# Mixture-of-experts routing in two batches, the first of them beside the last steps of the recurrence

**Profile.** The page is one execution under the profiler, slowest core; times in us unless marked ns, Lnnn a source line. Parts: engine busy times, 40 slices in busy tenths (PEclk is TensorE's granted clock), DMA queues, the critical chain, the costliest instruction groups (busy, mean ns, idle before and its releaser), DMA issues.

```text
span 751.8 us, 17134 instructions
## 1 busy us (share of the span) xinstructions
PE 651.7 (87%) x5721; PEld 530.4 (71%) x5721; DVE 567.3 (75%) x962; ACT 427.9 (57%) x1110; POOL 522.0 (69%) x428
## 2 busy tenths in 40 slices
PE   7699999999999979777788888888989899850996
PEld 5367777776776747467778787888878888740986
DVE  3567777777777734899999999999999999130674
ACT  3577777777777724545444555545555544350663
POOL 1288777877787722478898888888888888326344
PEclk9999999999999989999999999999999999955999
DMA  8122233222233490000000000000000000333331
GB/s 178 38 51 53 53 53 54 52 54 54 53 53 56 99 155 18 1 0 1 1 1 1 1 3 0 1 0 0 0 0 0 0 0 0 113 133 105 93 94 43
DMA packets 44556, 31.28 MB, mean 42 GB/s; under 512 B 14400, under 2 KB 42624, under 8 KB 44144
## 3 DMA queue, kind: packets, MB, share of 16 engines
q1 hardware_dynamic: 43024, 27.29, 17.9%
q0 software_dynamic: 1504, 3.62, 1.4%
HBM read 22.70 MB, written 8.20 MB: 41 GB/s over the span
## 4 chain that ended last, share of the span: by engine, by line
PE 41%; DVE 35%; issue 13%; POOL 3%; DVEq 2%; ACT 2%; DMA 1%; POOLq 0%; SPq 0%; ACTq 0%
DVE P L1260 10%; DVE pair L1277 9%; DVE pair L1286 8%; PE bank L409 7%; PE pair L398 5%; PE bank L386 5%; PE bank L425 5%; PE bank L370 4%; PE bank L427 3%; DVE S L1267 3%; POOL sorted_dram L1050 2%; DVE dlt L1272 2%; PE pair L471 2%; DVEq L1373 1%; PE bank L374 1%
## 5 line engine op out<-in xcount | busy, mean ns | idle before, releaser
L492 PE MATMUL bank<-P,cst 128*128 128x128 f32 x1024 | 146.5, 288 | 43.9 <-DVE P L1260 43.9
L492 PEld LDWEIGHTS bank<-P,cst 128*128 128x128 f32 x1024 | 125.6, 193 | 61.0 <-DVE P L1260 58.0
L1002 POOL TENSOR_TENSOR A<-S,now 128x1024 f32<-128x1024 f32 x64 | 122.3, 1912 | 56.4 <-DVE S L1267 38.1
L1011 POOL TENSOR_TENSOR QP<-S,now 128x1024 f32<-128x1024 f32 x64 | 150.1, 2366 | 1.3 <-PE bank L558 0.8
L721 ACT ACTIVATE rowf<-pair,nmx 128x257 f32<-128x257 f32 x256 | 118.0, 474 | 24.9 <-DVE nmx L1094 24.9
L940 POOL TENSOR_TENSOR rowf<-rowf,rinv 128x1028 f32<-128x1028 f32 x64 | 121.6, 1900 | 2.5 <-DVE rinv L1110 2.5
L788 ACT ACTIVATE pair<-pair 128x1024 f32<-128x1024 f32 x64 | 64.5, 1008 | 99.5 <-DVE pair L1286 97.0
L558 PE MATMUL bank<-QP,cst 128*128 128x128 f32 x1024 | 120.3, 273 | 0.4 <-POOL QP L1011 0.3
L1094 DVE TENSOR_REDUCE nmx<-pair 128x2 f32<-128x514 f32 x128 | 82.7, 688 | 47.3 <-PE pair L398 47.2
L558 PEld LDWEIGHTS bank<-QP,cst 128*128 128x128 f32 x1024 | 117.3, 188 | 0.9 <-issue 0.5
L1267 DVE SCALAR_TENSOR_TENSOR S<-pair,wown,SP 128x1024 f32<-128x1024 f32 x64 | 82.0, 1281 | 2.9 <-ACT pair L788 1.1
(11 more groups left out here) (205 smaller groups left out, 1066.4 us busy)
## 6 DMA issues: line engine op xcount, KB each, us to landing
ctxr<-in_ctxT_dram SPq DMA_DIRECT2D x64, 129.0 KB, 2.8
vlast<-sorted_dram SPq DMA_DIRECT2D x64, 64.0 KB, 2.9
sorted_in<-sorted_dram SPq DMA_DIRECT2D x23, 129.0 KB, 2.1
sorted_dram<-cst SPq DMA_DIRECT2D x2, 1472.0 KB, 16.1
S<-in_w_dram SPq DMA_DIRECT2D x1, 2048.0 KB, 7.9
xcn<-in_w_dram SPq DMA_DIRECT2D x1, 2048.0 KB, 8.0
out_dram<-cst SPq DMA_DIRECT2D x1, 1472.0 KB, 15.7
cst<-in_cst_dram SPq DMA_DIRECT2D x1, 1343.0 KB, 12.3
```

The costliest lines, as they stand in the source:

```text
L492: last = mm(part, C("minus"), P1[:, g, :, m:m + 4], start=(m == 0), stop=(m == N_ST - 4))
L1002: pool.tensor_tensor(A[:, g, :, :], S[:, pos % 2, g, :, :], now[:, pos % 2, g, :].unsqueeze(2).to_broadcast([128, N_ST, N_ST]), ALU.mult). ...
L1011: pool.tensor_tensor(QP[:, pos % 2, g, :, :], S[:, (pos + 1) % 2, g, :, :], now[:, pos % 2, 2:3, :].to_broadcast([128, N_ST, N_ST]), ALU.m ...
```

**Starting point.**

- median of 3 runs: 753.32 us (753.19 to 756.16)
- the profiled execution: 753.8 us, span 751.8 us
- busy in the span: PE, DVE, POOL, ACT: 651.7, 567.3, 522.0, 427.9 us
- granted TensorE clock, mean: 0.963 of full
- 640 to 650 us (last step is read out): PE 9.73, DVE 1.28, ACT 2.81, POOL 5.22 us busy; clock 1.00
- 650 to 660 us (last quads): PE 8.19, DVE 0.85, ACT 3.91, POOL 0.00 us busy; clock 0.73
- 660 to 671 us (routing, rows): PE 8.71, DVE 6.20, ACT 9.74, POOL 0.00 us busy; clock 0.63
- 671 to 692 us (scatters): PE 0.00, DVE 0.98, ACT 0.00, POOL 15.88 us busy; clock 0.51

**Reference program.**

```python
def reference(x, ctx_1024, ...):
    x = x + _L0_xattn_ref(_layernorm(x, axis=-1), ctx_1024, ctx_1024, ...)   # cross attention, 257 keys
    x = x + _L0_attn_ref(_layernorm(x, axis=-1), ...)                        # recurrence over the 32 tokens
    x = x + _L0_ffn_ref(_layernorm(x, axis=-1), ...)                         # top-1 of 8 experts
    return x

def _L0_ffn_ref(hidden_states, Wr, W1, b1, W2, b2):
    B, S, D, E, F = (2, 256, 128, 8, 512)
    x = hidden_states.reshape(b * s, d)
    router_probs = jax.nn.softmax(x @ Wr, axis=-1)
    expert_idx = jnp.argmax(router_probs, axis=-1)
    p_max = jnp.max(router_probs, axis=-1, keepdims=True)
    ...
        h = jax.nn.gelu(x @ w1 + bb1, approximate=False)
        return h @ w2 + bb2
    ...
    out = p_max * next_states      # each token has the result of its own expert
```

**Change tried.** The routing is done in two batches. The early batch, chunks 0 to 9, chooses its experts, counts them and gets its slots right after the last update of the state, among the last readouts, and its 10 scatters are issued as their rows come, while the last quads are still read out; VectorE copies the rows of chunks 0 to 7. The late batch, chunks 10 to 15, is routed when the last logits are there: its tokens first fill the rows that the early batch left open in each expert's last tile, and then new tiles behind the early ones. The tile-to-expert list is the sum of the two. The readout of the last two quads now runs with both quads side by side: each has its own part of boT, VectorE adds the projection to x (before: TensorE through the identity, and ScalarE's copy), and the centred values go straight into xc and their squares into xn. Lines that are taken out are left out below where they stand in the kernel above.

```diff
 NQ = T // QS
+EARLY = slice(0, 10)
+LATE = slice(10, TOK // D)
 QC = slice(128, 128 + QT)
...
-            def quad_out(q, to):
-                return mm(to[:, QC], cst[0:G2 * N_ST, COL["wout"][0]:COL["wout"][1]], boT[:, :], start=False, stop=True)
+            def quad_out(q, to, k=0, onto_x=False):
+                return mm(to[:, QC], cst[0:G2 * N_ST, COL["wout"][0]:COL["wout"][1]], boT[:, k, :], start=not onto_x, stop=True)
...
+            def token_rows(c, xc_bank, x_bank):
+                for k in range(4):
+                    tr(xc_bank[:, k * D:(k + 1) * D], xc[:, cols(4 * c + k, D)], C("ident"))
+                for k in range(4):
+                    last = tr(x_bank[:, k * D:(k + 1) * D], x[:, cols(4 * c + k, D)], C("ident"))
+                last.then_inc(tx_mm, 1)
+            def end_logits(q, to):
+                for k in range(2):
+                    o = LG + k * (E + 1)
+                    mm(to[:, o:o + E], xc[:, cols(2 * q + k, D)], C("wr"), start=True, stop=True)
+                    last = mm(to[:, o + E:o + E + 1], xn[:, cols(2 * q + k, D)], C("mean")[:, 0:1], start=True, stop=True)
+                return last
+            def count_chunks(r, at):
+                n = (r.stop - r.start) * E
+                best = eeq[:, r, :].rearrange("p t e -> p (t e)")
+                mm(bank[0][0:n, 0:1], best, C("ones")[:, 0:1], start=True, stop=True).then_inc(column_mm, 1)
+                mm(bank[4][:, at:at + n], C("before"), best, start=True, stop=False)
+            def prefix_chunks(r, at):
+                n = (r.stop - r.start) * E
+                of_all = counts[0:n, 0:1].to_broadcast([n, 128])
+                mm(bank[4][:, at:at + n], of_all, chunks_below[0:n, :, :].rearrange("p t e -> p (t e)")[:, 0:n],
+                   start=False, stop=True)
+                mm(bank[4][:, at + n:at + n + E], of_all, same_expert[0:n, :], start=True, stop=True).then_inc(count_mm, 1)
             for half in range(2):
                 readout(T - 2, T - 2, half)
...
+            pe.wait_ge(st_ok, G2 * (T + 1))
+            token_rows(0, bank[5], bank[6])
+            pe.wait_ge(best_ok, 1)
+            count_chunks(EARLY, 0)
             for half in range(2):
                 readout(T - 1, T - 1, half)
+            pe.wait_ge(column_sb, 1)
+            prefix_chunks(EARLY, 0)
             pe.wait_ge(dlt_ok, 2 * T)
             quad_halves(a, bank[1]).then_inc(end_mm, 1)
...
+            pe.wait_ge(slot_out, T - 7)
             pe.wait_ge(sq_sb, T)
             for k in range(2):
                 last = mm(bank[2][:, QC], C("ident"), SQ2[:, k, QS * b:T, :].rearrange("p t x -> p (t x)"),
                           start=(k == 0), stop=(k == 1))
             last.then_inc(end_mm, 1)
...
+            quad_logits(bank[7]).then_inc(end_mm, 1)
+            pe.wait_ge(end_sb, 1)
+            quad_halves(b, bank[1]).then_inc(end_mm, 1)
+            quad_out(a, bank[3]).then_inc(end_mm, 1)
+            pe.wait_ge(rows_sb, 1)
+            token_rows(1, bank[5], bank[6])
             pe.wait_ge(end_sb, 4)
...
+            quad_out(b, bank[0], 1).then_inc(end_mm, 1)
+            pe.wait_ge(x2_ok, 1)
+            quad_centre(a, bank[3]).then_inc(end_mm, 1)
+            pe.wait_ge(x2_ok, 2)
+            quad_centre(b, bank[0]).then_inc(end_mm, 1)
             pe.wait_ge(end_sb, 5)
...
+            end_logits(a, bank[2]).then_inc(end_mm, 1)
             pe.wait_ge(end_sb, 6)
...
+            end_logits(b, bank[1]).then_inc(r_mm, 1)
+            pe.wait_ge(rows_sb, 2)
+            token_rows(2, bank[5], bank[6])
+            token_rows(3, bank[7], bank[3])
+            pe.wait_ge(best_ok, 2)
+            count_chunks(LATE, 128)
+            pe.wait_ge(column_sb, 2)
+            prefix_chunks(LATE, 128)
+            pe.wait_ge(late_rows, 2)
+            pe.wait_ge(slot_ok, 2)
...
             a, b = NQ - 2, NQ - 1
+            def end_centre_out(q, frm):
+                nc.scalar.copy(xc[:, q * QT:(q + 1) * QT], frm[:, QC])
+                return af(xn[:, q * QT:(q + 1) * QT], frm[:, QC], ACT.Square)
+            def deviations(r):
+                af(std[:, r].unsqueeze(2), lgv[:, r, E:E + 1], ACT.Sqrt, bias=C("eps")).then_inc(std_ok, 1)
+            def scaled_row(k, frm, at):
+                af(tok_row[:, k, 0:D], frm[:, at * D:(at + 1) * D], ACT.Copy, scale=rstd[:, k:k + 1])
+            def x_rows(c, frm):
+                return nc.scalar.copy(tok_row[:, 4 * c:4 * c + 4, D:2 * D], frm[:, :].rearrange("p (k d) -> p k d", k=4))
+            act.wait_ge(slot_out, T - QS - 6)
+            deviations(EARLY)
             sq_out(T - 2, T - 2)
+            act.wait_ge(rt, 3)
+            af(eexp[:, EARLY, :], elog[:, EARLY, :], ACT.Exp).then_inc(rt_exp, 1)
+            af(table_of[:, :], C("eps"), ACT.Sigmoid)
+            sq_out(T - 1, T - 1)
             act.wait_ge(end_mm, 1)
...
+            halves_out(bank[1]).then_inc(end_sb, 1)
             act.wait_ge(end_mm, 2)
...
+            sum_out(b, bank[2]).then_inc(end_sb, 1)
             act.wait_ge(end_mm, 3)
...
+            logits_out(a - 1, bank[7]).then_inc(end_sb, 1)
             act.wait_ge(end_mm, 4)
...
+            halves_out(bank[1], 1).then_inc(end_sb, 1)
             act.wait_ge(end_mm, 7)
+            end_centre_out(a, bank[3]).then_inc(end_sb, 1)
+            act.wait_ge(end_mm, 8)
+            end_centre_out(b, bank[0]).then_inc(end_sb, 1)
+            act.wait_ge(end_mm, 9)
             logits_out(a, bank[2]).then_inc(end_sb, 1)
...
             act.wait_ge(r_mm, 1)
             logits_out(b, bank[1]).then_inc(end_sb, 1)
...
             act.wait_ge(rstd_ok, 1)
...
+            act.wait_ge(tx_mm, 3)
+            for k in range(8, EARLY.stop):
+                scaled_row(k, bank[5], k - 8)
+            x_rows(2, bank[6]).then_inc(late_rows, 1)
+            act.wait_ge(end_sb, 8)
+            deviations(LATE)
+            act.wait_ge(rt, 6)
+            af(eexp[:, LATE, :], elog[:, LATE, :], ACT.Exp).then_inc(rt_exp, 1)
+            act.wait_ge(rstd_ok, 2)
+            act.wait_ge(tx_mm, 4)
+            for k in range(LATE.start, 12):
+                scaled_row(k, bank[5], k - 8)
+            for k in range(12, TT):
+                scaled_row(k, bank[7], k - 12)
+            x_rows(3, bank[3]).then_inc(late_rows, 1)
             def tile_out(j, pos):
...
             pool.wait_ge(pad_out, 64)
...
+            def scatter(k):
                 pool.indirect_dma_start(sorted_d, bass.IndirectOffsetOnAxis(slotu[:, k:k + 1], 0),
                                         tok_row[:, k, :], None).then_inc(sorted_out, 16)
+            pool.wait_ge(slot_ok, 1)
+            pool.wait_ge(row_ok, 2)
+            pool.wait_ge(rows_sb, 1)
+            for k in range(4):
+                scatter(k)
+            pool.wait_ge(rows_sb, 2)
+            for k in range(4, 8):
+                scatter(k)
+            pool.wait_ge(late_rows, 1)
+            for k in range(8, EARLY.stop):
+                scatter(k)
+            pool.wait_ge(slot_ok, 2)
+            pool.wait_ge(row_ok, 3)
+            pool.wait_ge(late_rows, 2)
+            for k in range(LATE.start, TT):
+                scatter(k)
             for j in range(SLT):
                 pool.wait_ge(e_sb, j + 1)
...
+            def choose(r):
+                n = r.stop - r.start
+                lg, eq, d = lgv[:, r, 0:E], eeq[:, r, :], elog[:, r, :]
+                top = emax[:, r].unsqueeze(2).to_broadcast([128, n, E])
+                link(v.tensor_reduce(emax[:, r], lg, AX.X, ALU.max))
+                link(v.tensor_tensor(eq, lg, top, ALU.is_ge))
+                v.tensor_tensor(d, lg, top, ALU.subtract).then_inc(rt, 1)
+                link(v.tensor_tensor(eq, eq, C("falling").unsqueeze(1).to_broadcast([128, n, E]), ALU.mult))
+                link(v.tensor_reduce(efirst[:, r], eq, AX.X, ALU.max))
+                v.tensor_tensor(eq, eq, efirst[:, r].unsqueeze(2).to_broadcast([128, n, E]), ALU.is_equal).then_inc(best_ok, 1)
+            def scale_logits(r, part):
+                n = r.stop - r.start
+                dve.wait_ge(std_ok, part)
+                v.reciprocal(rstd[:, r], std[:, r]).then_inc(rstd_ok, 1)
+                dve.wait_ge(rstd_ok, part)
+                dve.wait_ge(rt, 3 * part - 2 if part == 1 else 4)
+                v.tensor_tensor(elog[:, r, :], elog[:, r, :], rstd[:, r].unsqueeze(2).to_broadcast([128, n, E]),
+                                ALU.mult).then_inc(rt, 2)
+            def column_out(r, part):
+                n = (r.stop - r.start) * E
+                dve.wait_ge(column_mm, part)
+                v.tensor_copy(counts[0:n, :], bank[0][0:n, 0:1]).then_inc(column_sb, 1)
+            def weights(r, part):
+                dve.wait_ge(rt_exp, part)
+                link(v.tensor_reduce(esum[:, r], eexp[:, r, :], AX.X, ALU.add))
+                v.reciprocal(tok_row[:, r, 2 * D + 1:ROW], esum[:, r].unsqueeze(2)).then_inc(row_ok, 1)
+            def rows_out(c):
```

(140 more changed lines are left out.)

30 lines of the change are left out of this document (removed).

**Forecast.** The prediction took the serial path to bound the kernel, with expert tiles waiting for GpSimd's last scatter. Its terms, -12.7 us and +2.5 us, summed to -10.2 us, hence 743.2 us, between 740.5 and 747.0.

**After the run.** Faster: a run takes 1.6% less time than it did.

The changed kernel took 742.84 us (median of 4 runs, 740.34 to 743.78) against 754.70 us before (median of 4, 753.19 to 756.16): a ratio of 0.9844, 95% interval 0.9811 to 0.9877, which is 11.9 us less (9.3 to 14.3). The profiled execution took 742.58 us with a span of 740.5 us.

The account below looks back on a forecast made before the run.

Parts of the forecast that it names:

- ten scatters taken off the path: On GpSimd, ten of 16 scatters ahead of the expert tiles go out early, 1.27 us each: 12.7 us less.
- the term of +2.5 us: The first late scatter on GpSimd comes at 673.5 us against 671.15 us before: about 2.5 us lost.
- The early scatters are out in time: GpSimd issues the first scatter at about 654 us and the tenth at 668 us, before the late slots are known.
- The late logits: The last logits, after the readouts of the last quads, come at 660 to 661.5 us.
- TensorE's eight transposes and the early counts: Work put on TensorE ahead of the last readout, claimed to make it 1 to 2 us later.
- The two quads side by side: The new readout of the last quads saves about as much as TensorE's added early work costs, 1 to 2 us.
- From the late logits to the first late scatter: Late routing, from logits at 660 to 661.5 us to the first late scatter at 673.5 us.
- The 16 transposes: Transposes needed ahead of the late slots, 0.27 us each, 4.4 us in all.
- its rows and the first table load: ScalarE copies rows of chunks 8 and 9 ahead of its square roots and two table loads of 1.28 us.
- The 14 operations on VectorE: After the counts of the late routing, VectorE has 14 operations of 0.3 us instead of 8.
- the slots' 6 us: The old way from the last logits to the slots, 660.05 to 665.94 us, taken as the base for the late routing.
- Tiles and their time stay the same: The expert tiles after the last scatter and their count are unchanged; no term in the sum.

**Why the prediction was right, and which of its steps were off.**

The prediction was 743.2 us, 10.2 us less than before: ten scatters taken off the path (-12.7 us), and a late batch that is ready 2.5 us later (+2.5 us). Measured were 742.84 us, 11.9 us less, with 9.3 to 14.3 us as the interval. The mechanism was the one forecast; the term of +2.5 us was put together from parts that were off in both directions.

**The main cause: ten of 16 scatters no longer stand between the routing and the expert tiles.** GpSimd issues one each 1.27 us (0.97 us and 0.30 us of issue), before and after. From the first scatter that waits for all logits to the last it was 19.48 us before and is 6.55 us now, 12.9 us less; 12.7 us were predicted. With the two-batch routing and the new readout left in and only the scatters held back until the late slots were there, the kernel took 758.18 us, 0.6% over the kernel before: all the gain, and a little more, was gone. In single executions side by side this kernel and the changed one took 755.88 and 743.18 us, 12.7 us apart. With two chunks moved from the early batch to the late one, the late scatters took 9.09 us from the first to the last in place of 6.55 us, two spacings, and the way from the late logits to the first of them stayed as it was (9.43 us against 9.69 us).

**The early scatters are out in time: right.** They were put at 654 to 668 us, in a time scale in which the last state update starts at 640.71 us, so 13 to 27 us after it. They came 14.6 to 28.7 us after it in the first trace, the tenth 5.4 us ahead of the first late one, and 13.0 to 24.7 us after it in the second.

**The late batch starts 2.5 us later: near in size only in the mean of two traces, and off in both of its parts.** The first late scatter came 34.12 and 29.78 us after the last state update, against 30.44 us before: +3.7 and -0.7 us, 1.5 us in the mean.

- The late logits were put at 19.3 to 20.8 us after the last state update. They came at 24.4 us in one trace and 20.1 us in the other. That TensorE's eight transposes and the early counts would hold up the last readout by 1 to 2 us was right: it started 5.71 us after the last state update, 3.78 us before the change. TensorE had waited 1.7 us there for VectorE's choice of experts, whose comparison was held up by a GpSimd product (2.37 us in place of 0.24 us). The prediction left out the clock. In five traces with this wait, of this kernel and of variants of it, the readout took 5.41 or 5.42 us four times, with a stretch at half clock, and 3.79 us once, with full clock; in three traces without the wait it took 3.85 us. Ahead of the late logits the slower trace had a second stretch at half clock (the centring matmuls 2.07 against 1.28 us). Of the 4.3 us between the two traces 1.6 us are the readout's, and the other 2.7 us came between its end and the late logits.
- The two quads side by side were to save about as much as the early work costs. They did not. In a run with the early counts put behind the last readout, this readout ended 7.63 us after the last state update, as before the change, and the clock fell at the same place (13.7 and 13.8 us after it); but the late logits came at 22.51 us and not at 19.34 us, 3.2 us later. The counts (1.0 us) and eight more transposes (1.9 us), which TensorE did not have there before, are about as much. That the faster trace of the changed kernel came as early as 20.1 us is luck: TensorE's clock stayed full until 19.1 us after the last state update.
- From the late logits to the first late scatter, 12 to 13.5 us were forecast; it was 9.69 us in both traces (11.10 us before). The 16 transposes took 3.4 us and not 4.4 us. The wait behind them was ScalarE's, as forecast: its rows and the first table load came ahead of the square roots, for which VectorE stood idle 3.06 us in the slower trace. The 14 operations on VectorE, put at 0.3 us each, took 3.0 us in all (668.37 to 671.36 us), because their operands are smaller: 128x64 elements and less, 0.23 us at most, against 128x128 and 0.29 us before. The prediction also set its new path beside the wrong old one. It took the slots' 6 us, but before the change the slots were ready at 666.11 us and the first scatter waited 5 us more, for ScalarE's copies of the rows (first line). Now the early rows are out of the way, and it waits for VectorE's last operation, the weights (second line).

```profile
671.15 1.16 POOL L1050 DMA_INDIRECT sorted_dram<-rowf,slotu  x1 [25.34 <-ACT rowf L898]
```

```profile
672.46 1.07 POOL L1077 DMA_INDIRECT sorted_dram<-rowf,slotu  x1 [4.47 <-DVE rowf L1386]
```

In the slower trace the misses nearly cancel: the late logits came 3.6 to 5.1 us later than forecast, the way from there was 2.3 to 3.8 us shorter, and the first late scatter came at 34.1 us, where 32.8 us were forecast. In the faster trace only the shorter way is left, and it came 3.0 us earlier than forecast. That the whole came within 0.4 us of the forecast is in this part luck.

**Tiles and their time stay the same: right.** From the last scatter to the end 61.17 us before, 61.49 and 61.53 us after.

**A part of the difference between single traces is none of the change's.** The last state update started at 640.71 us in the trace before and at 638.34 and 643.31 us in two of the changed kernel, with the same code ahead of it. Two spans compared as they stand (751.8 and 740.5 us, 11.3 us apart) hide that 2.4 us of that lay ahead of the changed part, and that the changed part gave 8.9 us in this trace and 13.3 us in the other. Both are counted against a single trace of the kernel before, whose own spread is not known.

**What stays open.** What makes the granted clock fall at one place in one execution and at another in the next was not found; only that it does so with and without the early scatters (13.8 us after the last state update before the change, 16.8 and 19.1 us in the changed kernel, 27.1 and 20.4 us with its scatters held back). The wait of TensorE for the choice was taken away by putting the counts behind the last readout. The time was 741.88 us, the same within the intervals; in its trace the half-clock stretch ahead of the late logits set in 3 us earlier than in the slower trace of the changed kernel, and whether nothing was gained or the clock hid it can't be told from that.

**What to carry to other kernels.**

Where one engine issues a row of equal commands and all others wait for the last, the gain of a split is the number taken out times the spacing of starts (here 1.27 us, not the 0.97 us of one), if the early part is done before the late part is known: check that with the time of the last early and the first late one. Count traces from a point that both programs share, just ahead of the change, before you compare them; with a clock that falls here or there, one trace told of 8.9 us and the next of 13.3 us for the same program. When work is put beside another engine's, look in a trace whether the two hold each other up before you price it by its length alone (here 2.37 us against 0.24 us).

**What the runs showed of the hardware.**

A VectorE operation with two operands in SBUF waited out a whole GpSimd product. The choice's comparison (128x80 elements) took 2.37 us beside a GpSimd multiplication that started 0.10 us ahead of it and took 2.36 us; with the choice held until GpSimd was done the comparison took 0.24 us. With two chunks fewer in it (128x64 elements) it took 2.36 us all the same. A reduction of 128x80 elements, with one operand, took 0.23 us beside GpSimd's next multiplication but one (0.75 us). Beside one of GpSimd's scatters the comparison of the late batch (128x48 elements) took 0.21 us. The Trainium skill, GPSIMD Engine Reference, section "Key points", states that GpSimd shares its SBUF interfaces with VectorE and contends with VectorE instructions that have two SBUF inputs; the Trainium skill's page SBUF — State Buffer, section "Who interferes with whom", calls this an exclusive lock. These traces agree: 2.37 us beside the product, 0.24 us without it.

The granted clock of TensorE, 1.00 or 0.50 of 2.4 GHz, fell at places that differ from one execution of a program to the next: the readout of the last step took 5.41 us in one trace of the changed kernel and 3.79 us in another, behind the same 1.7 us in which TensorE did nothing. Over ten runs of the kernel with the batches cut at 8 chunks the mean granted clock went from 0.954 to 0.966 and the time from 750.83 to 745.01 us.
